# A decoder layer on one core: the list of 1727 steps that orders all engines in its attention, written anew

### What is the reference?

```python
x = layernorm(x + self_attention(x))         # 16 heads of 16, rotary, no mask
x = layernorm(x + cross_attention(x, ctx))   # 16 heads of 64, biases on Q, K, V and out
x = layernorm(x + experts(x))                # 14 experts, top 1

# cross attention
scores = einsum('bhsk,bhtk->bhst', Q, K) / sqrt(64)
allowed = (t <= s) & (t < source_seq_len)
heads = softmax(where(allowed, scores, -1e6)) @ V

# experts: each token goes through the expert with its largest logit
out = (gelu(x @ w1[e] + b1[e]) @ w2[e] + b2[e]) * softmax(x @ router_w)[e]
```

### What was edited?

The string `STEPS` is replaced by another with the same 1727 tokens, each of the same kind and so on the same engine; over half of them stand elsewhere. The longest common order of the two lists has 490 tokens. By engine, the steps that keep their order: PE 247 of 464, ACT 236 of 356, DVE 285 of 603, POOL 147 of 234, SP 68 of 70. The two on SP that move are `held.0` and `held.1`, to behind `move.15.0.12`. The banks that `banks_in_turn` gives to the projections follow the new list. Two edits stand beside it: `warm.n` writes its own column of `table_mark`, and the last insertions of the second expert wait for `hot_v` instead of `hot_p`.

The diff, cut to the beginning of both lists, the first two batches of the cross attention, `held`, the end, and the edits in the code:

```diff
 STEPS = """
-check.3 xT.0 xT_hi.0 spread.1 spread.0 bias.s.0 xT_lo.0 w_hi.0 check.4 w_hi.1 spread_out.1 spread_out.0 w_lo_v.0 xT.1 check.5 xT_hi.1 w_lo_v.1 bias.s.1 xT_lo.1
-check.6 v.0 v.1 check.7 v_out.0 qk.0 check.8 v_out.1 check.9 qk_out.0 check.10 cT.0 xT.2 cT_hi.0 rot.0 check.11
-xT_hi.2 w_hi.3 bias.s.2 cT_lo.0 check.12 xT_lo.2 w_lo_v.3 check.13 w_hi.4 rot_sum.0 check.14 qk.1 check.15 w_lo_v.4
-qkT.0 qk_out.1 qkT_out_a.0 xT.3 rot.1 cT.1 xT_hi.3 bias.s.3 cT_hi.1 keys_p.0 w_hi.5 cT_lo.1 xT_lo.3 K.0.0 rot_sum.1
-w_lo_p.5 qkT.1 w_hi.6 K_out_v.0.0 scores.s.0.0 qkT_out_v.1 qk.2 w_lo_p.6 max.s.0.0.0 max.s.0.0.1 w_hi.2 max.s.0.1.0
-exp.s.0.0.0 K.0.1 w_lo_v.2 keys_p.1 qk_out.2 exp.s.0.0.1 K_out_v.0.1 K.0.2 max.s.0.1.1 exp.s.0.1.0 inv.s.0.0 rot.2
-norm.s.0.0.0 V.0.0 late.0 norm.s.0.0.1 K_out_v.0.2 turn.s.0.0.0 exp.s.0.1.1 copy_v.s.0.0.0 K.0.3 mask.0 V_out_a.0.0
-rot_sum.2 turn.s.0.0.1 inv.s.0.1 K_out_a.0.3 norm.s.0.1.0 scores.s.1.0 copy_v.s.0.0.1 qkT.2 norm.s.0.1.1 max.s.1.0.0
-turn.s.0.1.0 max.s.1.0.1 qkT_out_a.2 qk.3 max.s.1.1.0 copy_a.s.0.1.0 keys_p.2 max.s.1.1.1 exp.s.1.0.0 turn.s.0.1.1
-qk_out.3 V.0.1 w_hi.9 copy_v.s.0.1.1 rot.3 exp.s.1.0.1 w_lo_p.9 pv.s.0.1 cT.2 V_out_v.0.1 w_hi.10 inv.s.1.0 v.2
-rot_sum.3 exp.s.1.1.0 w_lo_v.10 norm.s.1.0.0 norm.s.1.0.1 turn.s.1.0.0 o_hi.s.0.1 v_out.2 cT_hi.2 o_lo.s.0.1 qkT.3
-copy_a.s.1.0.0 cT_lo.2 exp.s.1.1.1 turn.s.1.0.1 qkT_out_v.3 V.1.0 copy_v.s.1.0.1 keys_p.3 inv.s.1.1 scores.s.2.0
-norm.s.1.1.0 V.1.1 max.s.2.0.0 norm.s.1.1.1 max.s.2.0.1 exp.s.2.0.0 keys_p.4 max.s.2.1.0 turn.s.1.1.0 max.s.2.1.1
-c_load.4 move.0.0.0 copy_a.s.1.1.0 move.0.1.0 vb_hi.0 turn.s.1.1.1 move.1.0.0 move.1.1.0 copy_v.s.1.1.1 exp.s.2.0.1
...
-K_out_a.1.3 yT.3 copy_v.s.5.1.1 bias.x.3 exp.x.0.1.1 yT_out_v.3 V.2.0 inv.x.0.1 turn.x.0.0.0 norm.x.0.1.0 Q.1.0
-exp.x.1.0.0 norm.x.0.1.1 pv.s.5.1 Q_out_a.1.0 scores.x.1.1 copy_v.x.0.0.0 o_hi.s.5.1 o_lo.s.5.1 turn.x.0.0.1
-max.x.1.1.0 Q.1.1 exp.x.1.0.1 copy_v.x.0.0.1 mask.2 max.x.1.1.1 inv.x.1.0 turn.x.0.1.0 Q_out_a.1.1 norm.x.1.0.0
-pv.x.0.0 copy_v.x.0.1.0 exp.x.1.1.0 norm.x.1.0.1 turn.x.0.1.1 move.2.0.1 V.2.1 copy_v.x.0.1.1 o_hi.x.0.0 exp.x.1.1.1
-o_lo.x.0.0 turn.x.1.0.0 pv.x.0.1 copy_v.x.1.0.0 inv.x.1.1 turn.x.1.0.1 V_out_a.2.0 norm.x.1.1.0 move.2.1.1
-scores.s.6.0 o_hi.x.0.1 copy_v.x.1.0.1 move.2.0.2 norm.x.1.1.1 o_lo.x.0.1 turn.x.1.1.0 max.s.6.0.0 pv.x.1.0
-copy_a.x.1.1.0 max.s.6.0.1 exp.s.6.0.0 turn.x.1.1.1 max.s.6.1.0 move.3.0.2 xT.6 V_out_v.2.1 bias.s.6 copy_a.x.1.1.1
...
-max.x.12.0.0 out.12 logits_out.8 exp.x.12.0.0 max.x.12.0.1 scores.x.12.1 added.s.12 held.0 stats.s.12 exp.x.12.0.1 K.6.0
...
-exp.x.14.1.1 turn.x.14.0.1 max.x.15.0.0 Q.6.3 copy_v.x.14.0.1 exp.x.15.0.0 inv.x.14.1 max.x.15.0.1 pv.x.14.0
-norm.x.14.1.0 Q_out_v.6.3 exp.x.15.0.1 norm.x.14.1.1 scores.x.15.1 o_hi.x.14.0 inv.x.15.0 turn.x.14.1.0 max.x.15.1.0
-rows.0 norm.x.15.0.0 copy_a.x.14.1.0 o_lo.x.14.0 rows.1 rows_out.0 exp.x.15.1.0 norm.x.15.0.1 turn.x.14.1.1
-max.x.15.1.1 b1T.0 rows_out.1 b1T_out.0 copy_v.x.14.1.1 fc1.0 turn.x.15.0.0 exp.x.15.1.1 pv.x.14.1 copy_v.x.15.0.0
-warm.0 turn.x.15.0.1 o_hi.x.14.1 inv.x.15.1 norm.x.15.1.0 copy_a.x.15.0.1 o_lo.x.14.1 fc1.1 gelu.0 pv.x.15.0
-norm.x.15.1.1 turn.x.15.1.0 o_hi.x.15.0 wo.11 copy_a.x.15.1.0 o_lo.x.15.0 gelu.1 turn.x.15.1.1 added.x.11
-copy_a.x.15.1.1 stats.x.11 rT.11 id.11 rT_out_a.11 pv.x.15.1 rstd.x.11 logits.11 o_hi.x.15.1 ln.x.11 warm.1
-o_lo.x.15.1 logits_out.11 wo.12 top.5 scale.5 choose.5 count.5 gate.5 rank.5 added.x.12 insert.0.4 place.5 id.12
-rT.12 insert.1.4 hot_v.5 stats.x.12 hot_p.5 rT_out_a.12 logits.12 logits_out.12 rstd.x.12 fc2.0 top.6 choose.6
-count.6 scatter.10 scale.6 ln.x.12 rank.6 fc2.1 scatter.11 gate.6 warm.2 insert.0.5 insert.1.5 place.6 scatter.12
-hot_v.6 insert.0.6 insert.1.6
+xT.0 w_hi.0 spread.1 w_hi.1 xT_hi.0 xT.1 spread_out.1 xT_hi.1 spread.0 w_lo_v.0 xT_lo.0 w_lo_v.1 xT_lo.1 v.0
+spread_out.0 v.1 v_out.0 qk.0 v_out.1 xT.2 qk_out.0 xT_hi.2 xT_lo.2 cT.0 rot.0 qk.1 cT_hi.0 w_hi.3 w_hi.4 cT_lo.0
+rot_sum.0 w_lo_v.3 qkT.0 qkT_out_a.0 check.3 keys_p.0 check.4 qk_out.1 cT.1 w_lo_v.4 xT.3 cT_hi.1 xT_hi.3 scores.s.0.0
+w_hi.5 cT_lo.1 xT_lo.3 K.0.0 rot.1 w_lo_p.5 w_hi.6 K.0.1 K_out_v.0.0 max.s.0.0.0 w_lo_p.6 qk.2 exp.s.0.0.0 rot_sum.1
+K_out_v.0.1 max.s.0.0.1 exp.s.0.0.1 qk_out.2 qkT.1 check.5 check.6 max.s.0.1.0 V.0.0 qkT_out_v.1 inv.s.0.0 exp.s.0.1.0
+bias.s.0 check.7 check.8 max.s.0.1.1 rot.2 K.0.2 V_out_a.0.0 w_hi.2 exp.s.0.1.1 norm.s.0.0.0 bias.s.1 norm.s.0.0.1
+check.9 turn.s.0.0.0 K.0.3 late.0 K_out_v.0.2 copy_v.s.0.0.0 rot_sum.2 keys_p.1 scores.s.1.0 K_out_a.0.3 w_lo_v.2
+inv.s.0.1 max.s.1.0.0 norm.s.0.1.0 check.10 check.11 norm.s.0.1.1 qkT.2 turn.s.0.0.1 qkT_out_a.2 V.0.1 exp.s.1.0.0
+copy_v.s.0.0.1 max.s.1.0.1 max.s.1.1.0 turn.s.0.1.0 exp.s.1.0.1 qk.3 V_out_v.0.1 max.s.1.1.1 copy_a.s.0.1.0 inv.s.1.0
+norm.s.1.0.0 exp.s.1.1.0 qk_out.3 turn.s.0.1.1 v.2 copy_v.s.0.1.1 keys_p.2 exp.s.1.1.1 rot.3 cT.2 turn.s.1.0.0
+c_load.4 pv.s.0.1 norm.s.1.0.1 check.12 cT_hi.2 scores.s.2.0 move.0.0.0 copy_a.s.1.0.0 inv.s.1.1 v_out.2 rot_sum.3
+w_hi.9 w_hi.10 turn.s.1.0.1 move.0.1.0 copy_v.s.1.0.1 norm.s.1.1.0 norm.s.1.1.1 check.13 w_lo_p.9 move.1.0.0 qkT.3
+cT_lo.2 turn.s.1.1.0 move.1.1.0 v.3 max.s.2.0.0 qkT_out_v.3 max.s.2.0.1 copy_a.s.1.1.0 o_hi.s.0.1 o_lo.s.0.1
+exp.s.2.0.0 turn.s.1.1.1 V.1.0 copy_v.s.1.1.1 exp.s.2.0.1 w_lo_v.10 bias.s.2 check.14 check.15 pv.s.1.1 V_out_v.1.0
+o_hi.s.1.1 v_out.3 inv.s.2.0 move.1.0.1 V.1.1 vb_hi.0 norm.s.2.0.0 norm.s.2.0.1 bias.s.3 o_lo.s.1.1 max.s.2.1.0
+max.s.2.1.1 exp.s.2.1.0 vb_lo.0 turn.s.2.0.0 out.0 exp.s.2.1.1 copy_v.s.2.0.0 added.s.0 turn.s.2.0.1 V_out_v.1.1
...
+qkT_out_a.5 ln.s.3 turn.s.5.1.0 inv.x.0.0 copy_v.s.5.1.0 K_out_v.1.2 max.x.0.1.1 scores.x.1.0 exp.x.0.1.0 turn.s.5.1.1
+K.1.3 x_load.7 exp.x.0.1.1 max.x.1.0.0 yT.3 norm.x.0.0.0 copy_v.s.5.1.1 turn.x.0.0.0 exp.x.1.0.0 pv.s.5.1 o_hi.s.5.1
+inv.x.0.1 bias.x.0 norm.x.0.0.1 norm.x.0.1.0 norm.x.0.1.1 yT_out_v.3 Q.1.0 Q_out_a.1.0 K_out_a.1.3 max.x.1.0.1
+copy_v.x.0.0.0 o_lo.s.5.1 turn.x.0.0.1 scores.x.1.1 copy_v.x.0.0.1 pv.x.0.0 max.x.1.1.0 turn.x.0.1.0 copy_v.x.0.1.0
+move.2.0.1 V.2.0 max.x.1.1.1 exp.x.1.0.1 o_hi.x.0.0 exp.x.1.1.0 inv.x.1.0 keys_p.6 norm.x.1.0.0 turn.x.0.1.1 Q.1.1
+copy_v.x.0.1.1 o_lo.x.0.0 exp.x.1.1.1 turn.x.1.0.0 copy_v.x.1.0.0 Q_out_a.1.1 V_out_a.2.0 pv.x.0.1 scores.s.6.0
+inv.x.1.1 max.s.6.0.0 norm.x.1.0.1 norm.x.1.1.0 bias.s.4 turn.x.1.0.1 o_hi.x.0.1 move.2.1.1 xT.6 xT_hi.6 exp.s.6.0.0
+Q.1.2 copy_v.x.1.0.1 o_lo.x.0.1 move.2.0.2 pv.x.1.0 xT_lo.6 mask.2 max.s.6.0.1 max.s.6.1.0 Q_out_v.1.2 turn.x.1.1.0
+move.3.0.2 V.2.1 v.7 exp.s.6.0.1 inv.s.6.0 copy_a.x.1.1.0 o_hi.x.1.0 max.s.6.1.1 o_lo.x.1.0 V_out_v.2.1 norm.x.1.1.1
+turn.x.1.1.1 copy_a.x.1.1.1 exp.s.6.1.0 scores.x.2.0 move.2.1.2 max.x.2.0.0 v_out.7 max.x.2.0.1 norm.s.6.0.0
...
+turn.x.13.1.1 added.x.9 stats.x.9 K.6.2 rT.9 pv.x.13.0 rT_out_v.9 logits.9 K_out_a.6.2 o_hi.x.13.0 copy_a.x.13.1.1
+move.14.1.11 move.15.0.12 held.0 held.1 scores.x.14.0 logits_out.9 o_lo.x.13.0 top.4 rstd.x.9 scores.x.14.1 scale.4
...
+rows.1 b1T.0 rows_out.1 b1T_out.0 copy_a.x.15.0.1 norm.x.15.1.1 id.11 turn.x.15.1.0 pv.x.15.0 copy_a.x.15.1.0
+turn.x.15.1.1 id.12 stats.x.10 bias.x.12 rstd.x.10 wo.11 warm.0 o_hi.x.15.0 o_lo.x.15.0 ln.x.10 gelu.0 copy_a.x.15.1.1
+pv.x.15.1 o_hi.x.15.1 added.x.11 rT.11 rT_out_a.11 stats.x.11 fc1.1 o_lo.x.15.1 rstd.x.11 logits.11 gelu.1 wo.12
+ln.x.11 logits_out.11 top.5 warm.1 choose.5 scale.5 count.5 gate.5 rank.5 place.5 added.x.12 hot_p.5 hot_v.5
+insert.0.4 insert.1.4 rT.12 rT_out_a.12 logits.12 stats.x.12 rstd.x.12 logits_out.12 top.6 ln.x.12 scale.6 choose.6
+scatter.10 insert.0.5 insert.1.5 fc2.0 gate.6 warm.2 scatter.11 count.6 rank.6 fc2.1 place.6 hot_v.6 scatter.12
+insert.0.6 insert.1.6
 """
...
-            table_mark = ab("table_mark", [1, 1])
+            table_mark = ab("table_mark", [1, 3])
...
-                        act.activation(table_mark[:, :], ident[0:1, 0:1], (ACT.Gelu, ACT.Exp, ACT.Gelu)[n])
+                        act.activation(table_mark[:, n:n + 1], ident[0:1, 0:1], (ACT.Gelu, ACT.Exp, ACT.Gelu)[n])
...
-                            wait(*(biased.at(("hot_p", n)) if ("hot_p", n) in biased.place else taken_by["vector"].at(("hot_v", n))))
+                            wait(*(biased.at(("hot_p", n)) if e == 0 and ("hot_p", n) in biased.place else taken_by["vector"].at(("hot_v", n))))
```

262 lines of the change are left out of this document (129 added, 133 removed).

### What does the profiler show before the change?

One profiled execution on the slowest core, in us unless ns is written; L12 is line 12 of the kernel. 1 busy time (PEld: TensorE's weight loads), 2 busy tenths in 40 slices (PEclk: granted clock), 3 DMA queues, 4 the chain that ended last, 5 costly groups with the idle time before them and its releaser, 6 DMA issues.

```text
span 511.4 us, 12736 instructions
## 1 busy us (share of the span) xinstructions
PE 468.0 (92%) x4467; PEld 400.3 (78%) x4467; DVE 347.7 (68%) x967; ACT 310.1 (61%) x1407; POOL 216.7 (42%) x300
## 2 busy tenths in 40 slices
...
GB/s 190 145 187 27 40 97 167 218 64 180 33 166 63 79 125 129 174 134 158 45 179 32 173 33 177 19 216 11 37 169 34 79 331 170 172 376 372 362 39 17
DMA packets 43548, 69.32 MB, mean 136 GB/s; under 512 B 12289, under 2 KB 33782, under 8 KB 42765
## 3 DMA queue, kind: packets, MB, share of 16 engines
...
## 4 chain that ended last, share of the span: by engine, by line
PE 72%; DVE 14%; DMA 5%; issue 3%; ACT 3%; POOL 2%; ACTq 0%; SPq 0%; DVEq 0%; POOLq 0%
PE bank L1432 27%; PE bank L1517 8%; PE bank L1660 7%; PE bank L1855 5%; PE bank L1844 5%; PE bank L1649 5%; PE bank L1689 4%; PE bank L1681 2%; PE bank L1626 2%; DMA vX<-v_tile 2%; DVE qk L1214 2%; ACT probs L1107 2%; PE bank L1476 2%; DVE rot L1212 2%; PE bank L1644 1%
## 5 line engine op out<-in xcount | busy, mean ns | idle before, releaser
L1107 ACT ACTIVATE probs<-bank,neg_max 100x100 f32<-100x100 f32 x512 | 169.9, 371 | 37.3 <-DVE neg_max L1244 28.5
L999 POOL TENSOR_TENSOR probs<-probs,row_inv 100x400 f32<-100x400 f32 x128 | 112.6, 899 | 107.1 <-DVE row_inv L1249 106.9
L1107 ACT ACTIVATION_READ_ACCUMULATOR probs<-bank,neg_max 100x1 f32 x512 | 119.6, 234 | 0.0
L1244 DVE TENSOR_REDUCE neg_max<-bank 100x4 f32<-100x400 f32 x128 | 68.5, 563 | 12.2 <-PE bank L1626 6.2
L1660 PE MATMUL bank<-ident,probs 100*100 100x100 f32 x512 | 67.7, 255 | 6.3 <-POOL probs L999 4.6
L1660 PEld LDWEIGHTS bank<-ident,probs 100*100 100x100 f32 x512 | 50.6, 130 | 18.0 <-POOL probs L999 6.5
L1116 ACT COPY probsT<-bank 100x400 f32<-100x400 f32 x62 | 30.8, 496 | 40.5 <-PE bank L1660 34.5
L1256 DVE COPY probsT<-bank 100x400 f32<-100x400 f32 x66 | 37.5, 569 | 23.6 <-PE bank L1660 17.8
L1517 PE MATMUL bank<-yT,W_Q 128*128 128x250 f32 (+1 forms) x224 | 51.4, 373 | 0.4 <-DVE v_tile L1271 0.4
L1432 PE MATMUL bank<-cT_h,W_K 128*128 128x250 f32 (+1 forms) x224 | 46.5, 293 | 5.1 <-DVE cT_l L1180 2.2
L1517 PEld LDWEIGHTS bank<-yT,W_Q 128*128 128x128 f32 x224 | 39.5, 195 | 4.9 <-DVE v_tile L1271 0.7
...
## 6 DMA issues: line engine op xcount, KB each, us to landing
...
w<-in_L_ffn_w_dram SPq DMA_DIRECT2D x36, 512.0 KB, 6.3
...
kX<-in_L_xattn_WK_dram SPq DMA_DIRECT2D x2, 512.0 KB, 6.8
qX<-in_L_xattn_WV_dram SPq DMA_DIRECT2D x2, 512.0 KB, 6.5
```

The source lines that it names most:

```text
L999: probs_ready.mark(pool.tensor_tensor(v, v, r, ALU.mult), step)
L1107: i = act.activation(probs[:, k % SLOTS, w], sc_bank[p % 2 * 2 + u][0:T, w], ACT.Exp, bias=neg_max[:, k % SLOTS, h:h + 1], accum_out=row_s ...
L1244: max_ready.mark(dve.tensor_reduce(neg_max[:, k % SLOTS, :], src, AX_X, ALU.max, negate=True), step)
```

### How long did it take before?

| | |
|---|---|
| device time, median of 3 runs | 510.34 us (508.54, 510.34, 512.79) |
| span of the profiled execution | 511.4 us, 12736 instructions |
| its mean granted TensorE clock | 0.973 of full speed |
| busy: PE, PEld | 468.0 us (92%), 400.3 us (78%) |
| busy: DVE, ACT, POOL | 347.7 us (68%), 310.1 us (61%), 216.7 us (42%) |

### Did it help?

Faster: a run takes 3.8% less time than it did.

The changed kernel takes 491.2 us (median of 6 runs, 489.83 to 492.36) where the kernel before takes 510.08 us: a ratio of 0.9616, 95% interval 0.9581 to 0.9651. That is 18.9 us less, where 11 were forecast; the range of the prediction holds it, and the number lies nearest to the rival in which the whole walk holds (492 us). The two profiled executions differ by a little more, 511.4 against 490.6 us of span, as that of before is a long one of its kernel (see e9). All times are medians, from which one of the four runs of e6 (521.01 us) and one of the six of e7 (1109.5 us) are left out as slow.

A forecast was written before the change was run, and what follows sets the result against it. PE's own work was taken to bound the attention except at its beginning and near 120 us. 7.5 + 3.5 + 0 + 0 = 11 us off the 511.4 us span, less 1.06 for the median, said as 499.5 us; range 490 to 507.5.

The forecast's parts named there:

- the whole walk: Rival, whole kernel: start gives 12 us, 120 us 4.6, the rest 2, 18.6 in all, so 492 us; chance 0.19.
- the three waits in the earlier trace rows: Start: PE's waits of 4.1, 3.2 and 1.7 us for cT's low part, the softmax division and K's bias.
- The start: First 71.7 us: 6.4 us of waits plus 2 of clock less 1 for GpSimd, taken as 7.5; bounds -0.5 and 18.
- The walk to `qkT.0` and `K.0.0`: Start: step durations summed to 19.9 us for `qkT.0` and 23.4 us for `K.0.0`, keeping 2.2 us.
- The term of the clock: Start: with half of the long waits gone, 2 us for matmuls then at 2.4 GHz; bounds 0 and 6.
- The rule that spoke against the change: VectorE and GpSimd exclude each other on SBUF; a bias or division beside a rotation would cost both engines.
- The rival's 513 us: Start: GpSimd becomes the bound through checks, biases (8.9 us) and long divisions (7.8 us), 2.7 us worse; chance 0.08.
- Near 120 us: Around `pv.x.1.0`: the wait of 2.41 + 0.44 us and part of the slow Q go, 3.5 us; bounds 0 and 4.6.
- The rest of the attention: Middle, 7.55 us idle: new spacing should save some, moved scatters and biases may delay divisions; taken as 0, 6 either way.
- the end: Last scatter about 1 us later, against less waiting around `fc1.1`; taken as 0, bounds 1 us saved and 1.5 lost.
- The held loads: Two expert loads moved on SyncE to behind `pv.x.13.0`: 21 PE steps cover them, no cost; uncovered, `fc1.0` waits some 6 us.
- Waits that only moved: Rival: PE meets other waits of like size, start keeps 3 us, near 120 us nothing, 507 us; chance 0.18.

The follow-up runs named there:

- e9: Kernel before with one ScalarE step moved, V_out_a.2.0 from behind turn.x.1.0.1 to behind o_hi.x.0.1: 509.33 us, ratio 0.9975.
- e6: Kernel after with the low halves of weights 5 and 6 made on VectorE instead of GpSimd, at the same places: 488.71 us, ratio 0.9561.
- e7: Kernel after with GpSimd's context-length checks and first four biases back near the beginning, as in the old list: 490.45 us, ratio 0.9587.
- e2: New list up to Q.0.0, then the old list without those steps: 503.98 us, ratio 0.985 to the kernel before.
- e1: Old list up to Q.0.0, then the new list without those steps: 498.84 us, ratio 0.9763 to the kernel before.
- e5: Kernel after with VectorE's rot.1 and rot_sum.1 moved behind max.s.0.0.1, from ahead of K_out_v.0.0: 489.06 us, ratio 0.9564.
- e3: New list up to wo.0, then the old list without those steps: 501.42 us, ratio 0.9804 to the kernel before.
- e4: New list up to wo.10, then the old list for the last 20 us of the attention: 494.03 us, ratio 0.967 to the kernel before.
- e10: Kernel after with every scores step between wo.0 and rows.0 two PE steps later: 539.87 us, ratio 1.0553.
- e11: Kernel before with the 36 scores steps between wo.0 and rows.0 two PE steps earlier (the last one step): 548.56 us, ratio 1.0728.
- e8: Kernel after with 21 GpSimd biases, bias.s.4 to bias.x.11, back at their old-list places or right behind their transpose: 495.77 us, ratio 0.9712.
- e12: Old list up to v.0, then the new list, with weight halves 5 and 6 on VectorE, the second behind max.s.0.0.1: 488.67 us, ratio 0.9557.

### Why the prediction came out as it did, point by point

**What bounds the kernel.** That PE bounds the attention and that the three waits in the earlier trace rows are waits for an order holds: all three fell to 0.7 us or less, and one of 3.9 us on K's bias arose at another step. The sentence that a list can win only the 7.55 us of idle in the middle was wrong in kind. There the new list wins 7.4 us, of which PE's recorded idle time gives only 3.9 (7.1 to 3.2 us at equal work). The rest is time in which PE counts as busy. Call a step late by what the step ahead of it took beyond its median length in the table. From 95 to 360 us of work 13 steps start over 0.25 us late before, 8.8 us in all, with 6.9 us of recorded idle ahead of them; after, 8 steps do, 4.2 us in all, with 2.9. That is 4.7 us of the gain; the rest are shifts of less than 0.25 us at many steps, with next to no recorded idle. Some such time shows in the weight loads. The groups of the transposes' instructions, in the middle stretch before (132 to 426 us) and after (122 to 405 us), with the idle time ahead of them last:

```profile
L1660 PE MATMUL bank<-ident,probs 100*100 100x100 f32 x384 | 50.1, 252 | 2.4 <-POOL probs L999 1.4 <-DVE probsT L1256 1.0
L1660 PEld LDWEIGHTS bank<-ident,probs 100*100 100x100 f32 x384 | 37.5, 128 | 10.6 <-POOL probs L999 2.7 <-issue 2.3
```

```profile
L1658 PE MATMUL bank<-ident,probs 100*100 100x100 f32 x384 | 49.9, 252 | 0.3 <-ACT probsT L1114 0.3
L1658 PEld LDWEIGHTS bank<-ident,probs 100*100 100x100 f32 x384 | 37.8, 129 | 6.8 <-issue 1.2 <-POOL probs L997 0.4
```

The matmuls are as long as before; their idle time falls by 2.1 us, that of the weight loads by 3.8. How much of the hidden 3.5 us the weight loads account for was not separated.

**The start (7.5 us forecast).** Measured 7.0 and 7.6 us (e2, e1), 7.3 in the traces: the sum was right, its terms were not, and that they made up for each other is luck. (Its upper bound took 12 us for all idle time but the first x; 17.55 less 4.7 is 12.85.) The walk to `qkT.0` and `K.0.0` held within half a microsecond, and the 1.7 us ahead of `K.0.3` went. Then the walk failed at a step that it did not follow, `K_out_v.0.0` behind `rot.1`: `rot.1` took 6 us where `rot.0` took 1.97, and behind `K.0.1` a wait of 3.9 us arose. The 1.68 us that `scores.s.1.0` waits for GpSimd's keys are a second new wait. With these, PE's idle time fell by 1.8 us, where 6.4 less 1 were counted. The term of the clock was too small: 2 us were taken of bounds 0 and 6, and the same 416 products took 5.5 us less. As an estimate, the rise of the mean clock from 0.89 to 0.95 would by itself take 3.7 us off the 57.98 us of busy time. Which of the waits that went is worth how much of the clock was not separated.

**The rule that spoke against the change.** The Trainium skill, page "SBUF — State Buffer", section "Who interferes with whom", has a VectorE instruction with two SBUF inputs and a GpSimd instruction that reads SBUF exclude each other, the later one waiting for the whole of the earlier. The trace agrees: two of the rotation's instructions take 4.79 us with GpSimd's two weight halves (4.89 us) beside them, and 0.74 us in e6 without them. The prediction looked for this beside divisions and biases and asked whether GpSimd would become the bound; it met the weight halves, and its price was 2.1 to 2.5 us of time (e5, e6). The rival's 513 us did not come, since its larger part, the checks, costs nothing (e7). The first division beside a rotation does take 2.41 us, as the rival had it.

**Near 120 us (3.5 us).** In the traces 5.0 us, above the bound of 4.6; in times 1.0 (e9) and 2.6 (e2 to e3), below the forecast. The cause of the wait was right, its size in the time too large. How much this stall costs in most runs of the kernel before stays open.

**The rest of the attention (0, with 6 either way).** This is the step that failed: 7.4 us in the traces, and 10.2 us in times from wo.0 to the end (e3), of which the end holds 1.2 to 2.8 (e4). The prediction weighed numbers of steps between PE's steps against moved biases, and neither shows as the cause: the distance alone makes things far worse (e10, e11), the biases of the middle cost nothing (e8). What the runs show is that the waits listed above, of up to 1 us each, and many shorter ones belong to the old order there and go with it: counted as above, before, e2, e3 and e9 have 13 to 15 late starts there, worth 8.8 to 9.8 us, and after, e1, e7 and e12 have 8 or 9, worth 4.0 to 4.7. Which steps of VectorE and ScalarE end them was not tried one by one, nor was it separated what the banks do, which follow the list; so the cause of this part stays open below the level of the whole order.

**The held loads (nothing) and the end (0).** No wait stands ahead of `fc1.0`, so the loads cost nothing. The last scatter starts 20.1 us earlier than in the earlier trace rows (416.66 against 436.78), PE's last insertion 21.2 us earlier (416.71 against 437.87): the scatter is 1.0 us later in the stage, as worked out. PE's steps at the end give 1.2 us at equal work, and the experts' stage is 0.2 us longer.

**The rivals.** The time of the whole walk was 492 us, and 491.2 came, but by other shares: 12, 4.6 and 2 us were its sum, about 7.3, 1 to 2.6 and 9 to 10 were measured. That the time lies near this rival, and within a range that was widened to hold it, is luck. Waits that only moved were seen in the start, behind `K.0.1` and ahead of `scores.s.1.0`; at the second GpSimd is the releaser, which the prediction had named as a sign of its being wrong, but for 1.7 us and not as the bound.
